# Five token groups and ten units of lookahead in a two-layer mixture of experts

**Profile.** How to read it: one execution, slowest core, us unless ns; L and a number is a source line. 1 busy time by engine, 2 the same in 40 slices (tenths; PEclk the granted TensorE clock), 3 DMA queues, 4 the chain that set the end, 5 groups by cost and what they waited for, 6 DMA issues and landing times.

```text
span 450.0 us, 6907 instructions
## 1 busy us (share of the span) xinstructions
PE 422.2 (94%) x2290; PEld 338.3 (75%) x2290; DVE 352.3 (78%) x622; ACT 236.7 (53%) x584; POOL 156.9 (35%) x171
## 2 busy tenths in 40 slices
PE   0899989999998999998999999999999999999995
PEld 0786788888887899996756665666665799888884
DVE  5944977666667899979999999999998746556564
ACT  2646075877775999571222332223321473777773
POOL 4609800666552000003033233332234200655663
PEclk9999999999999999999999999999999978999999
DMA  8402000000000000005487777977779000000001
GB/s 248 127 1 94 1 1 2 1 1 0 0 0 0 2 2 0 0 1 95 81 159 132 132 138 140 172 131 130 131 139 172 2 1 0 1 17 17 17 19 36
DMA packets 13853, 26.41 MB, mean 59 GB/s; under 512 B 1844, under 2 KB 6911, under 8 KB 13511
## 3 DMA queue, kind: packets, MB, share of 16 engines
q0 software_dynamic: 7200, 19.66, 24.2%
q1 hardware_dynamic: 6108, 6.24, 4.7%
q10 hardware_dynamic: 522, 0.21, 0.2%
HBM read 5.26 MB, written 1.18 MB: 14 GB/s over the span
## 4 chain that ended last, share of the span: by engine, by line
PE 42%; issue 29%; POOL 14%; DVE 9%; ACT 3%; DMA 1%; POOLq 1%; SPq 0%; DVEq 0%
PE B L1162 21%; POOL hlo L274 14%; PE B L1119 10%; DVE prod L890 4%; PE B L942 3%; PE B L1170 2%; PE B L1169 2%; PE B L1054 1%; DMA X<-x_in 1%; PE B L1076 1%; DVE stats L590 1%; DVE value L808 1%; PE B L957 1%; ACT XN L368 1%; DVE fdlo L876 1%
## 5 line engine op out<-in xcount | busy, mean ns | idle before, releaser
L274 POOL TENSOR_TENSOR hlo<-hs,hhi 128x384 fp32r<-128x384 f32 x72 | 74.9, 1046 | 100.3 <-ACT hhi L416 100.3
L716 DVE TENSOR_TENSOR hs<-hg,B 128x384 f32<-128x384 f32 x96 | 53.0, 554 | 51.3 <-POOL hlo L274 42.4
L1162 PE MATMUL B<-prod,ident 128*128 128x384 f32 x240 | 84.7, 492 | 2.8 <-DVE prod L890 1.8
L333 POOL DMA_DIRECT2D prod<-prod x40 | 34.6, 866 | 142.1 <-DVE prod L890 134.2
L1162 PEld LDWEIGHTS B<-prod,ident 128*128 128x128 f32 x240 | 43.8, 189 | 33.7 <-DVE prod L890 8.2
L425 ACT ACTIVATE hg<-B,b 128x384 f32<-128x384 f32 x96 | 55.7, 582 | 25.0 <-PE B L947 25.0
L942 PE MATMUL B<-ident 128*128 128x128 f32 x436 | 57.2, 286 | 1.0 <-POOL X L328 1.0
L942 PEld LDWEIGHTS B<-ident 128*128 128x128 f32 x436 | 54.0, 200 | 2.0 <-POOL X L328 1.2
L1119 PE MATMUL B<-fstack,taps 128*128 128x384 f32 x288 | 52.9, 344 | 0.0
L1119 PEld LDWEIGHTS B<-fstack,taps 128*128 128x128 f32 x288 | 52.0, 188 | 0.0
L416 ACT CAST hhi<-hs 128x384 fp32r<-128x384 f32 x96 | 48.6, 506 | 3.6 <-DVE hs L716 2.4
(11 more groups left out here) (185 smaller groups left out, 780.0 us busy)
## 6 DMA issues: line engine op xcount, KB each, us to landing
prod<-prod POOLq DMA_DIRECT2D x40, 384.0 KB, 4.2
XN<-XN POOLq DMA_DIRECT2D x10, 384.0 KB, 4.5
wraw<-w_in SPq DMA_DIRECT2D x2, 1024.0 KB, 9.1
X<-x_in SPq DMA_DIRECT2D x6, 192.0 KB, 4.8
out<-X SPq DMA_DIRECT2D x6, 192.0 KB, 2.1
dft<-dft_in SPq DMA_DIRECT2D x1, 850.5 KB
syn<-syn_in SPq DMA_DIRECT2D x1, 567.0 KB
sel<-sel_in SPq DMA_DIRECT2D x1, 144.0 KB
```

The source lines that it names most:

```text
L274: nc.gpsimd.tensor_tensor(hlo[:, e % 4, :], hs[:, e % 2, :], hhi[:, e % 4, :].bitcast(f32), SUB).then_inc(m["lo_pool"], 1)
L333: nc.gpsimd.dma_start(pslot(c, dst), pslot(c, src), accum_op=ADD).then_inc(done, 16)
L716: tt(hs[:, e % 2, :], hg[:, e % 2, :], B[6 + e % 2][:, 0:GN], MUL).then_inc(m["hs_ready"], 1)
L1162: ins = mmul(B[g][:, 0:GN], ident[:, :], pslot(c, k)[:, h:h + GN], start=False, stop=last)
```

**Timings so far.**

- times of three runs: 448.12 us median, 446.93 to 451.5
- the profiled execution: 451.77 us, span 450.0 us
- PE busy: 422.2 us (94%)
- DVE busy: 352.3 us (78%)
- ACT busy: 236.7 us (53%)
- POOL busy: 156.9 us (35%)
- gelu, ACT L425, 384 columns: 96 times, mean 582 ns
- high part, ACT L416: 96 times, mean 506 ns
- product with the gate, DVE L716: 96 times, mean 554 ns
- rest, POOL L274: 72 times, mean 1046 ns

**Computes.**

```python
x = x + conv0(ln_c(x))            # spectral filter, 1x1 convolutions, masks
t = tokens(x); t = t + moe(ln_t(t), router0, w1, b1, w2, b2)
x = image(t)
x = x + conv1(ln_c(x))            # ten diffusion steps
t = tokens(x); t = t + moe(ln_t(t), router1, ...)

def moe(tokens, ...):             # N = 2304 tokens, D = 128, E = 8, TOP_K = 2
    probs = softmax(tokens @ router_w.T)
    rw, re = top_k(probs, 2); rw = rw / rw.sum(-1)
    combine = zeros((N, E)).at[arange(N)[:, None], re].set(rw)
    out = tokens
    for e in range(E):
        h = gelu(tokens @ w1[e] + b1[e])
        out = out + combine[:, e:e+1] * (h @ w2[e] + b2[e])
    return out
```

**Change tried.** The tokens are cut into five groups with the edges 0, 462, 924, 1384, 1844 and 2304, so that there are 40 units; the loops are written out. The ups and gelus of ten units run ahead of the downs: eight ahead of the transposes of the gates, two behind them; the 28 multiplications of the identity are gone. The gates are formed from one tanh instead of two sigmoids, between the fourth and the fifth gelu, and ScalarE loads the gelu's table ahead of the routing. The sum of XN into X is done by two accumulating DMAs that GpSimd issues instead of by VectorE. There are two accumulator banks and three spread banks; the accumulator is copied into CT. VectorE copies the gates of groups 2 to 5 ahead of its first product, and forms the rests of units 0 and 1 as well as of every fourth.

```diff
+EDGES = (0, 462, 924, 1384, 1844, N)
+MG = len(EDGES) - 1
+MW = EDGES[1]
+UNITS = MG * E
+AHEAD = 10
+GATES_AT = 4
+ROWS_AT = 8
+LAG = 3
...
+        def on_dve(u):
+            return u < 2 or u % 4 == 3
+
+        def lo_count(u, dve):
+            return sum(on_dve(k) == dve for k in range(u + 1))
+
+        def mcol(g):
+            return slice(EDGES[g], EDGES[g + 1])
+
+        def width(g):
+            return EDGES[g + 1] - EDGES[g]
+
+        def mtiles(g):
+            return slice(EDGES[g] // P, EDGES[g + 1] // P)
+
+        def sbank(u):
+            return B[(6, 7, 3)[u % 3]]
 
         VBANK = (0, 1, 4, 5, 7, 6)
...
+            def residual(l):
+                pool.wait_ge(ln_dve, G * (2 * l + 2))
+                pool.wait_ge(ln_act, G * (2 * l + 2))
+                for t in (slice(0, T // 2), slice(T // 2, T)):
+                    nc.gpsimd.dma_start(flat(X[:, t, :]), flat(XN[:, t, :]), accum_op=ADD).then_inc(moe[l]["res_done"], 16)
+
             def moe_pool(l):
                 m = moe[l]
-                with pool.Fori(0, G) as i:
-                    for e in range(E):
-                        if not on_dve(e):
-                            pool.wait_ge(m["hi_ready"], i * E + (e + 1))
-                            nc.gpsimd.tensor_tensor(hlo[:, e % 4, :], hs[:, e % 2, :], hhi[:, e % 4, :].bitcast(f32),
-                                                    SUB).then_inc(m["lo_pool"], 1)
+                residual(l)
+                for u in range(UNITS):
+                    if not on_dve(u):
+                        w = width(u // E)
+                        pool.wait_ge(m["hi_ready"], u + 1)
+                        nc.gpsimd.tensor_tensor(hlo[:, u % 4, 0:w], hs[:, u % 4, 0:w],
+                                                hhi[:, u % 4, 0:w].bitcast(f32), SUB).then_inc(m["lo_pool"], 1)
...
-            def route_act(l):
-                act.wait_ge(gap_ready, 2 * l + 2)
-                nc.scalar.activation(lgs[:, 4, :], lgs[:, 3, :], ACT.Sigmoid)
-                nc.scalar.activation(lgs[:, 5, :], lgs[:, 3, :], ACT.Sigmoid, scale=-1.0).then_inc(gate_ready, 1)
-                load_table(ACT.Gelu)
 
             def moe_act(l):
                 m = moe[l]
+
+                def gates():
+                    act.wait_ge(gap_ready, 2 * l + 2)
+                    nc.scalar.activation(lgs[:, 4, :], lgs[:, 3, :], ACT.Tanh, scale=0.5).then_inc(gate_ready, 1)
 
                 def rows_out():
                     act.wait_ge(combT_done, G * l + 2)
                     for g in range(2):
-                        nc.scalar.copy(combT[:, gcol(g)], comb_bank(g)).then_inc(combT_ready, 1)
-
-                def high(i, e):
-                    act.wait_ge(m["hs_ready"], i * E + (e + 1))
-                    nc.scalar.copy(hhi[:, e % 4, :], hs[:, e % 2, :]).then_inc(m["hi_ready"], 1)
-
-                def evac(i):
-                    act.wait_ge(m["acc_done"], i)
-                    nc.scalar.copy(accs[:, :], B[2][:, 0:GN]).then_inc(m["acc_ready"], 1)
-
-                def group(i, first):
-                    for e in range(E):
-                        act.wait_ge(m["up_done"], i * E + (e + 1))
-                        nc.scalar.activation(hg[:, e % 2, :], B[4 + e % 2][:, 0:GN], ACT.Gelu,
-                                             bias=b1[:, l, e:e + 1]).then_inc(m["gelu_done"], 1)
-                        if e == 2 and not first:
-                            evac(i)
-                        if first and e == 1:
-                            rows_out()
-                        if e >= 1:
-                            high(i, e - 1)
-                        elif not first:
-                            high(i - 1, E - 1)
-
-                group(0, True)
-                with act.Fori(1, G) as i:
-                    group(i, False)
-                high(G - 1, E - 1)
-                evac(G)
+                        nc.scalar.copy(combT[:, gcol(g)], comb_bank(g)).then_inc(combT_act, 1)
+
+                def gelu(u):
+                    w = width(u // E)
+                    act.wait_ge(m["up_done"], u + 1)
+                    nc.scalar.activation(hg[:, u % AHEAD, 0:w], B[4 + u % 2][:, 0:w], ACT.Gelu,
+                                         bias=b1[:, l, u % E:u % E + 1]).then_inc(m["gelu_done"], 1)
+
+                def high(u):
+                    w = width(u // E)
+                    act.wait_ge(m["hs_ready"], u + 1)
+                    nc.scalar.copy(hhi[:, u % 4, 0:w], hs[:, u % 4, 0:w]).then_inc(m["hi_ready"], 1)
+
+                def evac(g):
+                    act.wait_ge(m["acc_done"], g + 1)
+                    nc.scalar.copy(CT[:, mcol(g)], B[2 - g % 2][:, 0:width(g)]).then_inc(m["acc_ready"], 1)
+
+                for u in range(GATES_AT):
+                    gelu(u)
+                gates()
+                for u in range(GATES_AT, ROWS_AT):
+                    gelu(u)
+                rows_out()
+                for u in range(ROWS_AT, AHEAD):
+                    gelu(u)
+                for u in range(UNITS):
+                    high(u)
+                    if u + AHEAD < UNITS:
+                        gelu(u + AHEAD)
+                    if u % E == 1 and u > E:
+                        evac(u // E - 1)
+                evac(MG - 1)
...
+                stage(lambda t: tt(lg[:, 1, t], lg[:, 2, t], lg[:, 4, t], ADD))
+                stage(lambda t: tt(lg[:, 3, t], lg[:, 2, t], lg[:, 4, t], SUB))
+                stage(lambda t: ts(lg[:, 1, t], lg[:, 1, t], 0.5, None, MUL))
                 dve.wait_ge(gate_ready, l + 1)
-                stage(lambda t: tt(lg[:, 2, t], lg[:, 2, t], wide(lgs[:, 4, t]), MUL))
-                stage(lambda t: tt(lg[:, 4, t], lg[:, 4, t], wide(lgs[:, 5, t]), MUL))
-                stage(lambda t: tt(lg[:, 5, t], lg[:, 2, t], lg[:, 4, t], ADD))
+                stage(lambda t: stt(lg[:, 3, t], lg[:, 3, t], 0.5, wide(lgs[:, 4, t]), MUL, MUL))
+                stage(lambda t: tt(lg[:, 5, t], lg[:, 3, t], lg[:, 1, t], ADD))
...
+                for g in range(2, G):
+                    rows_out(g)
+                for u in range(UNITS):
+                    gate(u)
+                    if u >= 1 and on_dve(u - 1):
+                        low(u - 1)
+                    if u > E and u % E == 4:
+                        add_out(u // E - 1)
+                    if u > E and u % E == 6 and l == 0:
+                        stat(u // E - 1)
+                low(UNITS - 1)
+                add_out(MG - 1)
...
+                def spread(u):
+                    if u >= LAG:
+                        pe.wait_ge(m["hs_ready"], u - LAG + 1)
+                    mmul(sbank(u)[:, 0:width(u // E)], sel[:, u % E, :], combT[:, mcol(u // E)], start=True,
+                         stop=True).then_inc(m["spread_done"], 1)
+
+                def up(u):
+                    g, e = u // E, u % E
+                    if e == 0:
+                        pe.wait_ge(clo_ready, G * l + -(-EDGES[g + 1] // GN))
+                    if u >= 2:
+                        pe.wait_ge(m["gelu_done"], u - 1)
+                    exact(B[4 + u % 2][:, 0:width(g)], whi[:, 0, e, :], wlo[:, 0, e, :], chi[:, mcol(g)],
+                          clo[:, mcol(g)], True, True).then_inc(m["up_done"], 1)
+
+                def down(u):
+                    g, e = u // E, u % E
+                    w = width(g)
+                    acc = B[2 - g % 2][:, 0:w]
+                    if e == 0:
+                        if g >= 2:
+                            pe.wait_ge(m["acc_ready"], g - 1)
+                        mmul(acc, b2b[:, l, :], combT[:, mcol(g)], start=True, stop=False)
+                    if on_dve(u):
+                        pe.wait_ge(m["lo_dve"], lo_count(u, True))
                     else:
-                        pe.wait_ge(m["lo_pool"], i * PER + pool_rank(e))
-                    last = exact(B[2][:, 0:GN], whi[:, 1, e, :], wlo[:, 1, e, :], hhi[:, e % 4, :], hlo[:, e % 4, :],
+                        pe.wait_ge(m["lo_pool"], lo_count(u, False))
+                    last = exact(acc, whi[:, 1, e, :], wlo[:, 1, e, :], hhi[:, u % 4, 0:w], hlo[:, u % 4, 0:w],
                                  False, e == E - 1)
                     if e == E - 1:
                         last.then_inc(m["acc_done"], 1)
 
-                def back(i):
-                    pe.wait_ge(m["acc_ready"], i)
-                    for k in range(GT):
-                        last = tr(btile(0, k), accs[:, P * k:P * (k + 1)], ident[:, :])
+                def back(g):
+                    pe.wait_ge(m["acc_ready"], g + 1)
+                    if g:
+                        pe.wait_ge(m["x_out"], g)
+                    t = mtiles(g)
+                    for k in range(t.start, t.stop):
+                        last = tr(btile(0, k - t.start), CT[:, P * k:P * (k + 1)], ident[:, :])
                     last.then_inc(m["acct_done"], 1)
 
-                def group(i, col, nxt, first):
```

(155 more changed lines are left out.)

**After the run.** New time over old: 1.064, so slower.

The changed kernel takes 477.3 us (median of four runs, 475.5 to 481.0) against 449.8 us before (median of four, 446.9 to 454.2): a ratio of 1.064, 95% interval 1.053 to 1.076. The kernel is slower by 6.4%, where 439 us was forecast. The profiled execution took 475.49 us with a span of 473.7 us.

What follows compares the result with a forecast made beforehand. TensorE's matmuls were taken to bound the expert stages. Per layer, 5.7 us less, minus 1.2 at the start and 0.4 for a last group, gave 4.1; with 0.7 more in layer 1, 8.9 us: 439 us, 434.5 to 445.

Steps and rivals of the forecast that it cites:

- TensorE sets the pace, and ScalarE, VectorE and GpSimd keep below it, by their mean durations.: Expert stages: TensorE's seven 384-column matmuls take 1.23 us from spread to spread without idling; the other three engines stay below.
- The stretch from first to last down takes 55.9 us, 2.6 of them stalls.: Per layer: 248 matmuls 51.3 us, transposes some 2, stalls 2.6; 55.9 us in all, 5.7 less than before.
- 0.207 forecast: TensorE's time per matmul at 461 columns: 0.211 us if scaled by width from 0.176, taken as 0.207.
- The first down comes 1.2 us later.: Head of each expert stage: the first down comes 1.2 us later than before, when it followed the first gate transpose by 3.74.
- the two reasons given: For the first down's 1.2 us delay: four copies of gates on VectorE and two further ups stand ahead of it.
- the late tanh: Routing: ups at half clock cost twice, so the fourth gelu and the tanh behind it come late, about 1 us.
- Layer 1 gains a further 0.7 us.: Layer 1 routing: gates ready at 378.3 were taken only at 380.18, behind warming matmuls; 0.7 us gained beyond 4.1 per layer.
- The strongest way to slower: TensorE pauses without its warming matmuls, and the clock falls to half.: Head of both stages: half clock for some 10 us; with late gates the kernel ends at 451 us. Slower: chance 0.07.
- 8.9 forecast: Whole kernel: summed gain of 8.9 us, from 4.1 us per layer and a further 0.7 in layer 1.

**Why the prediction was wrong.**

**The main cause.** A unit is one expert of one token group: TensorE does its ups (first weights), ScalarE its gelu, VectorE the product with the gate, ScalarE the high part, GpSimd or VectorE the rest, and TensorE its downs (second weights). The change took away the distance between how far TensorE and ScalarE work ahead. Before, TensorE had done the ups of unit u+3 when it waited for the downs of unit u, while ScalarE took the gelu of u+2 behind the high part of u. In the changed kernel both engines are ten units ahead. An engine works in its written order, so the high part of a unit stands behind a gelu whose ups TensorE does just after the downs two units back. That closes a ring of TensorE, ScalarE and GpSimd of 4.18 us which carries the work on by two units, 2.09 us each, where TensorE needs 1.47. With ScalarE's gelu put one unit later and nothing else touched, the same ring carries three units, 1.39 us each, TensorE's own work is the longer again, and the kernel takes 442.5 us instead of 477.3. With the gelu put ahead of the high part, one unit a turn, it takes 664 us, part of that because the granted clock fell to half. The kernel before, with TensorE's ups two units ahead instead of three so that the distance is gone, goes from 447.5 to 495.8 us. The wider groups are not the cause: cut into six groups of 384 tokens the changed kernel takes 484.4 us.

**TensorE sets the pace, and ScalarE, VectorE and GpSimd keep below it, by their mean durations.** This is the step that failed. At the new width the gelu takes 645 ns, the high part 572, the product 630 and the rest 1192, and each engine's sum per unit does stay below 1.47 us (ScalarE's is 1.22). But a sum per engine says nothing of a path that goes through several of them in turn. The gelu, the high part and the rest laid end to end behind the three downs, the spread and the three ups (1.76 us) give 4.2 us, and the question was how many units lie between its start and its end. (The product is not on this path: VectorE has made it before ScalarE comes to the high part.) That could be read from the diff: `high(u)` then `gelu(u + AHEAD)` on ScalarE, `up(u + AHEAD)` then `down(u)` on TensorE. Before, by an estimate from the 3.64 us that a turn took at 384 columns (with six groups, and in the kernel before with two units ahead), the ring was at 3.64 / 3 = 1.21 us against 1.23 of TensorE's work. TensorE's downs waited only 1.7 us for GpSimd in the whole kernel, and the ring was close to binding all the same.

**The stretch from first to last down takes 55.9 us, 2.6 of them stalls.** It took 74.2 and 74.3 us. The work in it was sized well: a matmul of 461 columns passes in 0.21 us (0.207 forecast), and with ScalarE's gelu one unit later the stretch measured 56.0 us in layer 0. The two stretches took 36.6 us more than forecast, of 38 missed in all, and this is what the ring adds in waits.

**The first down comes 1.2 us later.** From the copy of the logits to the first down 10.96 us passed before (67.33 to 78.29) and 12.00 after (68.51 to 80.51): 1.0 us more. Of the two reasons given, the two further ups are in the trace: the first spread starts 2.34 us after the first transpose (78.05) instead of 1.06 (75.61). The four copies of gates on VectorE were done at 77.76, ahead of that spread, and delayed nothing. Nor did the late tanh, about 1 us by the forecast, come about: the transposes started 7.20 us after the copy of the logits, and 7.22 before. The tanh cost no load of a table: it ran at 72.20 and the next gelu at 72.58, while before a load of 1.28 us stood between sigmoid and gelu. The Trainium skill says (ScalarE activation tables: per-element evaluation and per-set limits, What a function is on this engine) that two functions in different sets are one load of 1283 ns apart and that two in one set need no switch; the traces agree, with a load of 1.28 us between sigmoid and gelu and none between tanh and gelu.

**Layer 1 gains a further 0.7 us.** From the logits to the first down it took 12.91 us before (371.01 to 383.92) and 11.97 after, 0.9 us less, where layer 0 took 1.0 more: a further gain of 2.0 us. The gates no longer wait behind warming matmuls: the transposes start 7.16 us after the copy of the logits, instead of 9.17. The half clock of the routing, 0.50 from 368 to 372 us before, was absent too, and no run tells how much of the 2.0 us is the clock's.

**The strongest way to slower: TensorE pauses without its warming matmuls, and the clock falls to half.** The kernel was slower, but by another road. The granted clock was 1.00 in every stretch of both stages up to the last one, 0.97, and the 25 us are gaps at all but full clock.

**Where the forecast gain is.** With the gelu one unit later the kernel is faster than the one before by about 5 us (ratio 0.988, interval 0.978 to 0.999, so between 0.5 and 10 us), of 8.9 forecast. The stretch from first to last down, where the forecast put its gain, went from 61.6 to 56.0 us in layer 0. So the changes together pay once the ring is out of the way, which hid this under 35 us; no run measures the lookahead over the routing apart from the wider groups and the rest.

**The wait list alone would have misled.** TensorE's idle time ahead of the downs is put down to GpSimd's rests (31.7 us). With ScalarE's gelu one unit later those waits fell to 3.6 us, while the rests stayed as long (1192 and 1207 ns). Nor was it a matter of buffers. The Trainium skill (Perfetto Trace Analysis, Optimization Strategy) says that the same gap, repeated for a stretch on the engine that should be full, can mean too little SBUF or PSUM for the next tile. Here the gap of 0.98 us came back every two units, and it went away with every buffer as it was. What repeated was the turn of a ring.

**What to carry to other kernels.**

When several engines work ahead of one another, write down for each hand-over which unit it concerns and follow one turn: the durations along it, divided by the number of units between its start and its end, is a second limit beside each engine's own sum. Depth of buffering does not enter it when the engines' written orders advance together; ten units ahead on both engines were worth less than three on one and two on the other. Let an engine in the middle lag its producer by one more place (442.5 us instead of 477.3), and do not put work that has only just been made possible ahead of work that the next engine waits for (664.1 us).

**What the runs showed that was not expected.**

With a turn of one unit, the gelu ahead of the high part, the clock was granted at 0.50 (1.2 GHz) in the stretch 100 to 120 us, where TensorE waited once in every unit for a gelu, a high part and a rest in turn. With a turn of two units it stayed at 1.00 through the changed kernel's stages but for their last stretch (0.97), in spite of a gap of about 1 us in every second unit. At half clock the seven matmuls of the turn took 3.18 us (101.64 to 104.82) instead of 1.78 (88.91 to 90.69). So here the longer waits went with a lower clock, and the lower clock lengthened the ring: 5.58 us a turn for 4.18.

The kernel with the gelu one unit later had a granted clock of 1.00 through both stages up to 430 us. At its end the last downs wait for GpSimd, by 0.90 and 0.70 us, and the clock is 0.59 in the last stretch:

```profile
430.00:438.00 8.00, 3.67 (x12) 2.21 (x10) 0.69 (x1) 0.54 (x1) 0.88 (x1) 0.59 0.12 33
```
